# Normalised rows on GpSimd, last masked product copied by ScalarE, last inverse update one-sided

### What does this kernel compute?

```python
# x: [8, 512, 256] fp32; 4 heads, DK = 128, DV = 64; 8 experts, 2 chosen per token, hidden size 1024
def delta_rule(q, k, v, beta):          # scan over the 512 tokens of a sequence
    pred  = einsum('bhk,bhkv->bhv', k_t, S)
    delta = (v_t - pred) * b_t[..., None]
    S     = S + k_t[..., :, None] * delta[..., None, :]
    o_t   = einsum('bhk,bhkv->bhv', q_t, S)
def attn(x):
    q, k, v, g = x @ Wq, x @ Wk, x @ Wv, x @ Wg      # split into heads
    beta = sigmoid(x @ Wb); k = k * rsqrt(sum(k*k) + 1e-12); q = q * DK**-0.5
    o = delta_rule(q, k, v, beta)
    o = o * rsqrt(mean(o*o) + 1e-5) * norm_w * (g * sigmoid(g))
    return o @ Wo
def ffn(x):
    probs = softmax(x @ router_w.T); vals, idx = top_k(probs, 2)
    for e in range(8):
        w = sum(where(idx == e, vals, 0))
        out += w[:, None] * (gelu(x @ w1[e].T) @ w2[e].T)
x = x + attn(layernorm(x))
x = x + ffn(layernorm(x))
```

### What does the change do?

GpSimd writes the normalised rows itself, behind the scale and shift that it already makes, and ScalarE's ln2 is gone. At the last level the mask keeps exactly the lower 64 rows of the product; VectorE's masked copy of all 128 partitions becomes a plain ScalarE copy of the lower 64, behind the copy-back of the next tile's level 1. And the last level's x_make leaves out the four matmuls that update X, and the copy-back takes XT alone, 256 columns in place of 512.

```diff
@@ GpSimd, ln2_scale
                 pool.tensor_scalar(r[:, 1:2], mv2[:, n % 2, 0:1], r[:, 0:1], -1.0, ALU.mult, ALU.mult).then_inc(s_rstd2, 1)
+                g = n // C
+                if g == 1:
+                    pool.wait_ge(s_spared, 16)
+                if g >= RG:
+                    pool.wait_ge(s_scat[g % RG][n % C], 32 * (g // RG))
+                done(pool, s_rstd2, n)
+                pool.tensor_scalar(rowA[:, g % RG * C + n % C, 0:D], x_s[:, n % XR, 0:D], r[:, 0:1], r[:, 1:2], ALU.mult, ALU.add).then_inc(s_xn2, 1)
@@ GpSimd, scatter
                 pool.wait_ge(s_slot, g + 1)
+                done(pool, s_xn2, m)
@@ ScalarE
-            def ln2(n):
...
-                act.activation(rowA[:, g % RG * C + n % C, 0:D], x_s[:, n % XR, 0:D], ACT.Identity, bias=r[:, 1:2], scale=r[:, 0:1]).then_inc(s_xn2, 1)
@@ ScalarE, x_evac
                 done(act, s_xps[q], n // 2, 6, lev)
+                if lev == LEVELS - 1:
+                    evac(odd(XT[:, n % RING, :, :], lev), packed(p_xt[q], lev)).then_inc(s_xup[q], 1)
+                    return
                 evac(changed(n % RING, lev), PS[q][:, :].rearrange("p (w n s) -> p w n s", w=2, s=1 << lev)).then_inc(s_xup[q], 1)
+
+            def last_y(n):
+                if not 0 <= n < T:
+                    return
+                q, lev = n % 2, LEVELS - 1
+                done(act, s_xps[1 - q], (n - 1) // 2, 6, lev)
+                done(act, s_yps[q], n // 2, 7, lev + 1)
+                low = slice(P // 2, P)
+                evac(even(Y[low, lev - 1, :, :], lev), packed(p_y[q][low], lev)).then_inc(s_ys[q], 1)
@@ ScalarE, the loop over tiles (and the same in the last tiles)
                 x_evac(i - 4, 4)
-                ln2(i - 6)
                 route_exp(i - 7)
...
                 x_evac(i - 3, 1)
+                last_y(i - 4)
                 oT_evac(i - 5)
@@ TensorE, x_make
                 for h in range(H):
-                    mm(packed(p_x[q], lev)[:, h], XT[:, r, h, :], even(Y[:, lev - 1, :, :], lev)[:, h])
+                    if lev < LEVELS - 1:
+                        mm(packed(p_x[q], lev)[:, h], XT[:, r, h, :], even(Y[:, lev - 1, :, :], lev)[:, h])
                     last = mm(packed(p_xt[q], lev)[:, h], Y[:, lev - 1, h, :], odd(XT[:, r, :, :], lev)[:, h])
@@ VectorE, the loop over tiles (and the same in the last tiles)
-                y_masked(i - 5, 6)
```

More of the change, by code:

```diff
@@ L1074, in _ @@
             x_evac(T - 3, 4)
-            ln2(T - 5)
             l_high(T - 2)
@@ L1079, in _ @@
             x_evac(T - 2, 1)
+            last_y(T - 3)
             oT_evac(T - 4)
@@ L1095, in _ @@
             x_evac(T - 2, 4)
-            ln2(T - 4)
             route_exp(T - 5)
@@ L1102, in _ @@
             x_evac(T - 1, 1)
+            last_y(T - 2)
             oT_evac(T - 3)
@@ L1113, in _ @@
             x_evac(T - 1, 4)
-            ln2(T - 3)
             o_square(T - 2)
@@ L1117, in _ @@
             x_evac(T - 1, 5)
+            last_y(T - 1)
             oT_evac(T - 2)
@@ L1124, in _ @@
             w_evac(T - 1)
-            ln2(T - 2)
             xT_hi(0, 0)
@@ L1133, in _ @@
             hidden(0, 0, range(1, 2))
-            ln2(T - 1)
             hidden(0, 0, range(2, 3))
@@ L2278, in _ @@
             first_counts()
-            y_masked(T - 2, 6)
             next_ranked(T - 5)
@@ L2302, in _ @@
             o_norm(T - 2)
-            y_masked(T - 1, 6)
             second_exp(T - 5)
```

### What did one profiled run look like?

The page is one execution under the profiler, slowest core; times in us unless marked ns, Lnnn a source line. Parts: engine busy times, 40 slices in busy tenths (PEclk is TensorE's granted clock), DMA queues, the critical chain, the costliest instruction groups (busy, mean ns, idle before and its releaser), DMA issues.

```text
span 929.5 us, 29189 instructions
## 1 busy us (share of the span) xinstructions
PE 851.7 (92%) x9822; PEld 651.7 (70%) x9823; DVE 633.3 (68%) x1843; ACT 596.5 (64%) x1615; POOL 446.6 (48%) x462
## 2 busy tenths in 40 slices
PE   3799999989989999899987979999999999999995
PEld 2477776767767777677766657777777777777773
DVE  4578898888888989889885665444445555545552
ACT  3488888878888878788766744444435555444551
POOL 3155555757667676666645552322223333222333
PEclk9899999999999999999995989999999999999998
DMA  6012222323222322322232153222232333322223
GB/s 221 2 52 82 82 64 75 109 77 105 82 92 84 101 91 84 105 81 88 76 118 78 54 142 49 48 47 42 41 48 53 48 60 48 51 45 45 46 35 35
DMA packets 50651, 67.12 MB, mean 72 GB/s; under 512 B 6464, under 2 KB 35008, under 8 KB 50528
## 3 DMA queue, kind: packets, MB, share of 16 engines
q1 hardware_dynamic: 36368, 46.45, 17.3%
q0 software_dynamic: 13344, 17.97, 11.3%
q10 hardware_dynamic: 816, 1.06, 0.3%
HBM read 41.84 MB, written 23.61 MB: 70 GB/s over the span
## 4 chain that ended last, share of the span: by engine, by line
PE 47%; ACT 3%; issue 3%; DVE 2%; POOL 1%; DMA 1%; DVEq 0%; POOLq 0%; ACTq 0%
PE ps L1159 45%; PE ps L1521 2%; ACT inverse_levels L799 1%; POOL out L779 0%; ACT kq_wvg L1066 0%; DVE inverse_levels L1834 0%; DMA out<-inverse_levels,yidx 0%; DVE inverse_levels L1784 0%; DMA wst<-w 0%; ACT k_sq L838 0%; ACT kq_wvg L858 0%; POOL w_lo L675 0%; ACT inverse_levels L930 0%; PE ps L1406 0%; ACT kq_wvg L799 0%
## 5 line engine op out<-in xcount | busy, mean ns | idle before, releaser
L799 ACT ACTIVATE inverse_levels<-ps 128x512 f16<-128x512 f32 (+1 forms) x292 | 156.9, 554 | 185.3 <-PE ps L1521 139.8
L779 POOL DMA_INDIRECT out<-inverse_levels,yidx x71 | 119.5, 1682 | 259.8 <-DVE inverse_levels L2263 196.5
L1159 PE MATMUL ps<-inverse_levels,w_hi 128*128 128x256 f16 (+1 forms) x1376 | 198.0, 255 | 1.2 <-ACT kq_wvg L1066 0.6
L1159 PE MATMUL ps<-inverse_levels,w_lo 128*128 128x256 f16 (+1 forms) x688 | 168.2, 255 | 0.0
L2226 DVE SCALAR_TENSOR_TENSOR KpAT<-kq_wvg,inverse_levels 128x512 f16<-128x512 f32 (+1 forms) x144 | 98.6, 687 | 96.8 <-ACT inverse_levels L799 94.3
L1159 PE MATMUL ps<-w_s,inverse_levels 128*128 x426 | 142.7, 383 | 6.8 <-issue 4.0
L1159 PEld LDWEIGHTS ps<-inverse_levels,w_hi 128*128 x1376 | 122.6, 98 | 15.4 <-issue 2.9
L1159 PE MATMUL ps<-w_s,KpAT 128*128 x426 | 117.0, 275 | 1.3 <-issue 1.3
L1066 ACT ACTIVATE kq_wvg<-ps 128x512 f32<-128x512 f32 (+1 forms) x144 | 84.9, 590 | 51.1 <-PE ps L1159 34.9
L1784 DVE CAST_PREDICATED inverse_levels<-mask_s,ps 128x256 f16<-128x256 int8 x192 | 82.2, 428 | 20.0 <-PE ps L1159 15.7
L622 POOL TENSOR_TENSOR kscale<-karg,fc 128x8 f32<-128x8 f32 x32 | 52.6, 1645 | 83.5 <-DVE karg L1714 83.5
(11 more groups left out here) (248 smaller groups left out, 1889.6 us busy)
## 6 DMA issues: line engine op xcount, KB each, us to landing
wst<-w SPq DMA_DIRECT2D x58, 256.0 KB, 2.9
inverse_levels<-eye SPq DMA_DIRECT2D x35, 256.0 KB, 5.0
x_s<-x SPq DMA_DIRECT2D x32, 128.0 KB, 2.6
out<-x_s SPq DMA_DIRECT2D x32, 128.0 KB, 1.7
x_s<-routed_rows SPq DMA_DIRECT2D x7, 260.0 KB
Lh<-routed_rows SPq DMA_DIRECT2D x7, 260.0 KB
Vp<-routed_rows SPq DMA_DIRECT2D x7, 260.0 KB
rowA<-routed_rows SPq DMA_DIRECT2D x7, 260.0 KB
```

The costliest lines, as they stand in the source:

```text
L779: pool.indirect_dma_start(out=out, out_offset=bass.IndirectOffsetOnAxis(ap=yidx[:, q, a:a + 1], axis=0), in_=yrow[:, q % 2, a, :], in_offs ...
L799: return act.activation(dst, src, ACT.Copy, scale=scale)
L1159: return pe.matmul(dst, lhsT, rhs, start=start, stop=stop, **kw)
```

### How fast was the old version?

| | us |
|---|---|
| median of 3 runs | 931.96 (931.13 to 932.59) |
| the profiled execution's own time | 931.32 |
| its span | 929.5 |
| PE busy | 851.7 (92%) |
| DVE busy | 633.3 (68%) |
| ACT busy | 596.5 (64%) |
| POOL busy | 446.6 (48%) |
| 250 to 350 us of the span: PE, DVE, ACT, POOL busy | 91.10, 87.61, 81.74, 69.04 |
| 600 to 900 us of the span: PE, DVE, ACT, POOL busy | 299.13, 152.75, 146.84, 90.06 |

### Faster or slower?

Change in run time: +0.6%.

| | us |
|---|---|
| before, median of 11 runs | 932.25 (928.95 to 934.62) |
| after, median of 11 runs | 937.72 (933.96 to 940.61) |
| ratio | 1.006, 95% interval 1.004 to 1.0079 |
| the profiled execution after, and its span | 934.88, 933.1 |

The change makes the kernel slower by 5.5 us. The page after gives PE 850.6, DVE 623.2, ACT 589.8 and POOL 463.7 us busy: three engines have less work, GpSimd has 17.1 us more. The experts' stage takes the same: from 600 to 900 us PE is busy 299.18 us, against 299.13.

What follows compares the result with a forecast made beforehand. No engine was taken as full in the first stage; GpSimd's order was what could keep the savings from the end. A loss of 7 us against a gain of 11 us gave -4 us, 928 us, 8 times in 10 between 917 and 941.

Steps and rivals of the forecast that it cites:

- no engine is full and the stage's order decides: First stage, 32 tiles of some 14.3 us: VectorE busy 88%, ScalarE 82%, GpSimd 69%; TensorE waits for round trips.
- The prices of what is removed and added: Per first-stage tile: ScalarE loses about 0.5 us, VectorE 0.43; GpSimd gains a pass of 0.6 to 0.8 us.
- three tiles of seven: First-stage tiles where GpSimd's pass delays ScalarE's first-norm scale by nearly its length: 0.5 us lost each, +7 us in all.
- the other four tiles of seven: First-stage tiles where GpSimd waits 1.1 us for VectorE, so the pass has room: about 0.6 us gained each, -11 us.
- The sum: Over the first stage, +7 us of loss against -11 us of gain: net -4 us, 928 us.
- the saving on ScalarE and VectorE counts: In each first-stage tile ScalarE loses about 0.5 us of work and VectorE 0.43, against a gain of about 0.6 us.
- The way to the other side: GpSimd's list sets the first stage's period; 0.3 us stays per tile, 10 us more, 942 us; slower had chance 0.35.

### Why was the prediction wrong?

The prediction was 928 us, 4 us less than before; measured were 937.72 us, 5.5 us more. The main cause of the slowdown is where the pass over the normalised rows was put in GpSimd's list. TensorE's residual releases that list in every tile, and ahead of three things that others wait for (a weight piece's low part, the first norm's scale, the output norm's root) it got 0.55 us longer, and 0.17 us more by a wait for its own result. With the rows back on ScalarE and all else of the change kept, the kernel took 928.45 us, 0.9966 of the kernel before it (931.39), against 1.006 (937.72) for the full change. With the same pass on the same engine just behind the output root it took 929.91 us, 0.9973.

- **That no engine is full and the stage's order decides.** Right. The busy time fell on TensorE, VectorE and ScalarE, and the time rose. A tile was put at 14.3 us, from seven in 100 us; from release to release seven took 103.46 us, 14.8 each. The sum of gains and losses doesn't rest on that.
- **The prices of what is removed and added.** Nearly right. The pass was put at 0.6 to 0.8 us and took 0.549, plus 0.17 us of waiting for its own scale; ScalarE's new copy was put at 0.35 and took 0.378. The halved copy-back was to save 0.2 us and saved an estimated 0.18: of 21 copies with a mean of 397 ns, 14 are others, which took 384 ns in the kernel with the rows alone on GpSimd, and that leaves 0.42 us for each of the seven halved ones, where the group of whole ones has 602 ns. Together ScalarE was to lose 0.5 us of work per tile and VectorE 0.43; over the 32 tiles their busy time fell by 6.7 and 10.1 us, 0.2 and 0.3 each. Why it is less stays open.
- **That in three tiles of seven, the short ones, the pass delays ScalarE by nearly all its length and costs 0.5 us.** The size is right in kind, the path isn't shown. The three went from 14.27, 14.27 and 14.30 us to 14.92, 14.93 and 15.07, +0.69 us each. ScalarE did wait for the first norm's scale after the change, 3.0 us in five waits in 100 us, but four of the five lie in the four long tiles, where the prediction saw room. In the tile that answers to the one it read (near 304 us) ScalarE took the scale without a wait, and that tile too went from 14.27 to 14.93 us. What was late in all of them is the output norm's root, which VectorE takes: it was ready 7.6 to 7.8 us behind the release of GpSimd's list, in place of 6.9 to 7.0.
- **That the other four tiles of seven have room and gain 0.6 us each.** This is the step that failed. GpSimd did wait 1.1 us for VectorE there, and the prediction took all of it as room. But the wait lies behind the first norm's scale, so it shields only the root, and 0.7 us of it went to the pass and its wait. The root came no earlier than 7.60 us behind the release in these tiles, against 7.8 to 8.0 before, and 6.9 to 7.0 in the short tiles before. So the tiles went from 15.02, 15.04, 15.22 and 15.34 us to 14.72, 14.67, 14.86 and 14.73, -0.41 us each, and not down to the 14.3 us of the short ones. Nor is it the work saved on VectorE and TensorE that shortened them: with the rows alone on GpSimd, and nothing saved on those two, the four took 14.81, 14.69, 14.87 and 14.79 us, -0.37 each. What is gone from them in both kernels is a VectorE instruction that was held for 1.0 to 1.2 us beside GpSimd (see the last section).
- **The sum.** For seven tiles it was 3 x 0.5 - 4 x 0.6 = -0.9 us; the trace shows 3 x 0.69 - 4 x 0.41 = +0.4 us, or 2 us in 32 tiles. That gives the sign but not all of the 5.5 us. The two profiled executions are 3.6 us apart (929.5 and 933.1), of which 1.1 us lie in the last 21 tiles, 0.8 us behind them and 1.8 us ahead of them; the rest of the 5.5 us between the medians is within the spread of single executions, some 6 us for either kernel.
- **That the saving on ScalarE and VectorE counts.** Only once GpSimd's list is out of the way. With the rows on GpSimd and nothing else changed the kernel took 937.39 us (1.0061), and with the masked copy put back on VectorE it took 937.23 us (1.0053): with the pass in that place, what the rest of the change saves doesn't show. With the full change the wait of ScalarE for VectorE's nL grew from 5.5 to 8.8 us in 100 us instead. Without the pass on GpSimd the rest of the change gains 0.3% (0.9966).
- **The way to the other side.** The prediction named it, GpSimd's list as the loop that sets the period, and gave it 942 us; it weighed it too low against the gain in the longer tiles. Measured was 937.72. Its way back to TensorE, through ScalarE, is doubtful: with the rows alone on GpSimd ScalarE waited only 0.6 us in 100 us for the first norm's scale, against 3.0 with the full change, and the kernel was as slow.

What stays open: with the pass behind the first weight piece's low part, but still ahead of the first norm's scale and the root, the kernel took 934.41 us, 1.0024 (0.9973 with the pass behind the root, timed beside it). So the place ahead of the scale and the root costs 0.5% against the one behind them. Whether the delay of the weight piece costs something more isn't clear: 1.0024 (1.0006 to 1.0041) and the full change's 1.006 (1.004 to 1.0079) weren't timed side by side, their intervals touch, and most tiles of the two profiles are equally long (14.67 and 14.72 us in the 17th). Between the scale and the root the traces point to the root. In the long tile of the kernel before that starts at 269.87 us the scale was ready after 5.37 us and only the root was late, 7.89 us, and the tile took 15.04 us; with the full change they were ready after 6.15 and 7.61 us in that tile and it took 14.67. But no run delayed one of them alone.

### What carries over to other kernels?

An engine that is half idle (GpSimd was busy 48% here) isn't free to take work at any place: its idle time lies in certain places of its fixed list. Read in the timeline which instruction waits for whom, and put the new one right ahead of a long wait (here 0.96 us for ScalarE or 1.93 us for VectorE), not between the release from the critical engine and the results that others take. A wait helps only what stands behind it: a result between the new work and the wait still comes late, as the first norm's scale did here. And when a wait is to swallow new work, what it swallows is no longer there as a gain: count it once.

### What did the runs show of the hardware that was not expected?

Tiles of the kernel before were of two lengths, some 14.3 and some 15.1 us, and the difference goes with a small VectorE instruction that stands still beside a GpSimd one. Of the seven tiles from 254.85 us on, each of the four long ones has one of 1.03 to 1.20 us some 2.1 us behind the release, and the three short ones have none. The timeline of the kernel before, GpSimd and then VectorE:

```profile
271.89 1.16 POOL L675 TENSOR_TENSOR w_lo<-wst,w_hi 128x512 f16<-128x512 f32 x1
```

```profile
271.95 1.17 DVE L1870 SCALAR_TENSOR_TENSOR at<-chosen,pos 128x64 f32<-128x64 f32 x1
```

Both end within 0.07 us of each other. Which instructions are hit depends on what lies beside them. Groups by shape from 150 to 480 us of the kernel before:

```profile
L1870 DVE SCALAR_TENSOR_TENSOR at<-chosen,pos 128x64 f32<-128x64 f32 x6 | 5.1, 851 | 0.0
...
L1870 DVE SCALAR_TENSOR_TENSOR rowA<-r,fc 128x4 f32<-128x4 f32 x6 | 1.2, 201 | 0.0
```

and of the kernel after:

```profile
L1877 DVE SCALAR_TENSOR_TENSOR rowA<-r,fc 128x4 f32<-128x4 f32 x5 | 4.5, 904 | 0.0
...
L1877 DVE SCALAR_TENSOR_TENSOR at<-chosen,pos 128x64 f32<-128x64 f32 x6 | 1.3, 215 | 0.0
```

An instruction over 4 columns took 904 ns on average after the change and 201 before, where GpSimd's 1.15 us subtraction, which the pass had shifted by 0.7 us, now lies over it; another fell from 851 to 215 ns. All of them read two SBUF tensors, as the subtraction on GpSimd does. The Trainium skill, GPSIMD Engine Reference, section 8 (Key points), says that GpSimd shares its SBUF interfaces with VectorE and that VectorE instructions with two SBUF inputs contend with it; the trace agrees, and shows that such an instruction can be held for the whole of a GpSimd instruction's length (1.17 us beside 1.16). It isn't the main cause of the slowdown: the tile from 285.98 to 300.79 us, with the rows alone moved to GpSimd, has no held instruction and is 14.81 us long, where the same tile took 14.27 us before. But it hides a part of what the pass costs, since the tiles that had been long lost their held instruction with the change.

The first tiles also differed between the profiled executions, which the comparison from the eleventh tile on leaves out. In the profile with the rows back on ScalarE the granted TensorE clock from 50 to 60 us was 0.83 on average, a mix of its 1.2 and 2.4 GHz levels, behind 10 us in which TensorE was busy for 8.39 us at 0.88. In the kernel before it was 1.00 from 50 to 60 us, behind 7.68 us busy at 0.93. GpSimd's third Ll began at 68.8 us against 66.06: some 2.7 us lost at the start, ahead of the tiles compared here.
